# First layer's attention: shift and exponential of a group's scores in four pieces instead of six

**Profiler page.** One profiled execution on the slowest core, in us unless ns is written; L12 is line 12 of the kernel. 1 busy time (PEld: TensorE's weight loads), 2 busy tenths in 40 slices (PEclk: granted clock), 3 DMA queues, 4 the chain that ended last, 5 costly groups with the idle time before them and its releaser, 6 DMA issues. The chain is left out here.

```text
span 2294.6 us, 42019 instructions
## 1 busy us (share of the span) xinstructions
PE 1955.0 (85%) x15717; PEld 1376.8 (60%) x15717; DVE 1604.9 (70%) x3024; ACT 1225.3 (53%) x2073; POOL 925.6 (40%) x902
## 2 busy tenths in 40 slices
PE   3589999999999986799999975599999986957668
PEld 3356565565565554588887853378887873534445
DVE  3487777867777865688788878788888875533354
ACT  0256565565655642377777752277777762212222
POOL 0166665766657561376777632243333300000000
PEclk7699999999999997699999986699999997987879
DMA  1300000000000005555555403556444300015500
GB/s 48 81 14 14 14 14 27 13 14 13 14 26 1 1 0 142 43 125 149 137 133 131 111 27 89 38 135 170 114 118 115 84 2 1 0 47 129 129 1 7
DMA packets 82882, 141.65 MB, mean 62 GB/s; under 512 B 25488, under 2 KB 63464, under 8 KB 77964
## 3 DMA queue, kind: packets, MB, share of 16 engines
q1 hardware_dynamic: 78992, 122.53, 23.2%
q10 hardware_dynamic: 3708, 16.67, 2.8%
HBM read 111.43 MB, written 27.75 MB: 61 GB/s over the span
## 5 line engine op out<-in xcount | busy, mean ns | idle before, releaser
L956 DVE CUSTOM_DVE_ANT_0 attn_prob<-attn_score,heads_bias 100x1444 f32<-100x1444 f32 x256 | 425.3, 1661 | 145.5 <-PE attn_score L804 141.8
L901 ACT ACTIVATE attn_prob<-attn_prob,attn_nmax 100x1444 f32<-100x1444 f32 x256 | 383.8, 1499 | 82.1 <-DVE attn_nmax L956 72.7
L1176 POOL TENSOR_TENSOR attn_acc<-attn_acc,attn_z 121x400 f32<-121x400 f32 (+2 forms) x352 | 366.4, 1041 | 71.1 <-ACT attn_z L1337 23.9
L814 PEld LDWEIGHTS attn_ring<-k_ident,attn_prob 100*121 100x121 f32 (+1 forms) x3072 | 369.6, 188 | 24.7 <-issue 1.9
L1330 ACT ACTIVATE attn_z<-attn_score,attn_bias 121x400 f32<-121x400 f32 (+2 forms) x416 | 246.1, 592 | 258.4 <-PE attn_score L1213 255.3
L1213 PE MATMUL attn_score<-attn_Q,attn_kT 128*121 128x400 f32 (+2 forms) x832 | 357.7, 514 | 22.1 <-DVE attn_rm L1392 17.7
L814 PE MATMUL attn_ring<-k_ident,attn_prob 100*121 100x100 f32 (+1 forms) x3072 | 367.9, 270 | 0.0
L1224 PE MATMUL attn_av<-attn_z,attn_V 121*128 121x400 f32 (+2 forms) x832 | 354.7, 511 | 0.0
L1396 DVE SCALAR_TENSOR_TENSOR attn_rm<-attn_score,attn_bias,attn_rm 121x400 f32<-121x400 f32 (+2 forms) x384 | 242.4, 631 | 159.4 <-ACT attn_z L1330 154.8
L762 POOL TENSOR_TENSOR attn_pT<-attn_pT,heads_GT 121x400 f32<-121x400 f32 x192 | 197.1, 1040 | 122.1 <-ACT attn_pT L894 121.5
L1213 PEld LDWEIGHTS attn_score<-attn_Q,attn_kT 128*121 128x121 f32 (+2 forms) x832 | 153.0, 187 | 154.3 <-issue 63.7
(11 more groups left out here) (442 smaller groups left out, 2727.4 us busy)
## 6 DMA issues: line engine op xcount, KB each, us to landing
heads_stack<-k SPq DMA_DIRECT2D x192, 270.8 KB
k<-heads_kparts SPq DMA_DIRECT2D x16, 1083.0 KB, 4.4
heads_ctxT<-ctxT ACTq DMA_DIRECT2D x12, 722.0 KB, 7.7
attn_kT<-ctxT SPq DMA_DIRECT2D x10, 722.0 KB, 9.2
attn_V<-in_ctx SPq DMA_DIRECT2D x10, 665.5 KB
ctxT<-attn_ctxT SPq DMA_DIRECT2D x8, 722.0 KB, 3.3
attn_ctx<-in_ctx SPq DMA_DIRECT2D x8, 665.5 KB
heads_Q<-q SPq DMA_DIRECT2D x16, 225.0 KB
```

What stands on the lines that cost most here:

```text
L814: i_ = nc.tensor.transpose(ps[0:kc, x * T:(x + 1) * T], prob[:, s % NP, c0:c0 + kc], ident[0:T, 0:T])
L901: nc.scalar.activation(p, p, ACT.Exp, bias=nmax[:, n % 2, h:h + 1], scale=-1.0, accum_out=den[:, n % 2, h:h + 1]).then_inc(prob_ready, 1)
L956: v.tensor_tensor_reduce(prob[:, s % NP, :], s_ps[0:T, 0:S2], bias[n % 2][:], 1.0, FLT_MAX, ALU.add, ALU.min, nmax[:, n % 2, h:h + 1]).the ...
L1176: nc.gpsimd.tensor_tensor(a[0:kc, :], a[0:kc, :], zz[0:kc, c, :], ALU.add).then_inc(summed, 1)
```

**Starting point.**

| | before |
|---|---|
| median of three runs | 2294.57 us |
| profiled execution, its own time | 2296.34 us |
| its span | 2294.6 us |
| TensorE busy, whole span | 1955.0 us (85%) |
| VectorE busy | 1604.9 us (70%) |
| ScalarE busy | 1225.3 us (53%) |
| GpSimd busy | 925.6 us (40%) |
| first layer's attention, first copy of scores to last | 100.5 to 829.1 us |
| TensorE busy in 200 to 400 us and 400 to 600 us | 191.50 and 191.34 of 200 us each |

**Reference program.**

```python
x = x + jnp.tanh(g_xattn[0]) * _L0_xattn_ref(ctx_1024, _layernorm(x), mask_BxS2_bk0, g1, b1, g2, b2, Wq, Wkv, Wout)

def _L0_xattn_ref(x, latents, mask, ...):
    ...
    weight = jnp.einsum('bhld,bhnd->bhln', q * scale, k * scale)
    weight = jnp.where(full_mask[:, None, None, :], weight, neg)
    weight = jax.nn.softmax(weight.astype(jnp.float32), axis=-1)
    out = jnp.einsum('bhln,bhnd->bhld', weight, v)
    ...
    return out.reshape(b, l, heads * dim_head) @ Wout
```

**Patch.** The 13 chunks of a group are cut into four parts of 3, 3, 3 and 4 chunks, where they were six of 2, 2, 2, 2, 2 and 3. One VectorE instruction shifts a part, one ScalarE instruction takes its exponential. The slots follow from the number of parts: shifts stand behind the maxima of chunks 4 to 7, exponentials behind the copies of chunks 5 to 8. TensorE's value products and GpSimd's sums wait for the part that their chunk is in.

```diff
 G0, NCH0, R0 = 4, NC_CTX + 1, 3
-PARTS0 = [(0, 2), (2, 4), (4, 6), (6, 8), (8, 10), (10, 13)]
+PARTS0 = [(0, 3), (3, 6), (6, 9), (9, 13)]
 PART_OF0 = [p for p, (lo, hi) in enumerate(PARTS0) for _ in range(lo, hi)]
 NP0 = len(PARTS0)
```

**Predicted.** The prediction took TensorE to bound the stage, waiting chiefly for VectorE; 4 us gained in third groups and some 1 us in the last batch, less 0.8 us at the end, made about -4 us: 2290.5 us, range 2284 to 2298 us.

**After the run.** Slower: a run takes 1.0% more time than it did.

| | before | after |
|---|---|---|
| median of six runs each | 2294.85 us | 2319.12 us (2312.05 to 2326.53) |
| ratio, 95% interval | | 1.0101 (1.0075 to 1.0126) |
| profiled execution / its span | 2296.34 / 2294.6 us | 2323.64 / 2321.9 us |
| VectorE / ScalarE busy | 1604.9 / 1225.3 us | 1610.3 / 1213.1 us |

The account below looks back on a forecast made before the run.

Parts of the forecast that it names:

- A four-chunk shift: VectorE's shift of the four-chunk part in each group: 1.82 us, worked out from the slope over two sizes.
- two shifts and two exponentials fewer in each group: Over 32 groups: 8 us of VectorE and 12 us of ScalarE saved, nearly all of it off the path.
- with the last shift two slots earlier this maximum can start about 0.55 us sooner: Third group of a batch: the maximum of chunk 10, held back by the last shift, starts about 0.55 us sooner.
- three score banks: In slots 4 to 8, they should cover the 1 to 2 us by which longer pieces delay copies and maxima.
- 0.55 us times seven: The earlier maximum of chunk 10 in a batch's third group, counted seven times: 4 us gained.
- forecast to gain 1 us: The four groups of the last batch, with their derived weights, should give some 1 us.
- The strongest way to the other side: Banks fail to cover longer pieces, TensorE waits 0.5 us in each of 32 groups: about 2307 us; slower by over 0.5%: 0.05.
- The 0.8 us that a later first exponential was to cost at the end: First exponential ends 0.76 us later; matters once, at the end, where TensorE waits for GpSimd's sum: 0.8 us back.

**Why the prediction was wrong.**

What bounds the stage was read rightly. TensorE was said to bound it and to wait for VectorE once in each batch, at the first maximum behind the twelve `ln_apply` (VectorE's normalisation of the next batch's values, in the third of a batch's four groups). That is where the time moved: the third groups of seven batches went from 188.7 to 204.5 us in sum.

The sizes of the longer pieces were right. A four-chunk shift was worked out at 1.82 us and measured 1.81; two shifts and two exponentials fewer in each group were called nearly worthless beside TensorE, and in the first and second groups of seven batches they gave 0.5 us in all.

The step that failed: "with the last shift two slots earlier this maximum can start about 0.55 us sooner". Here a shift is VectorE's subtraction of the maximum from a part of the scores, and a slot is the turn of one of the group's 13 chunks, 0 to 12. Only VectorE's queue was moved in that argument. A delay of copies and maxima by 1 to 2 us was seen, but in slots 4 to 8 alone, and put at nothing because three score banks should cover it; that VectorE itself waits for the copies, with the `ln_apply` behind it, was left out. The exponentials move with the shifts, in ScalarE's queue, and the last of them had grown to 1.54 us and now stood ahead of the copies of chunks 9 and 10, which the maxima of these chunks wait for. The last shift did end 2.0 us sooner in the group (14.5 against 16.5 us), but VectorE then sat idle for 1.45 us for ScalarE's copy; the maximum of chunk 10 started at 17.4 instead of 16.5 us, and the `ln_apply` 0.92 us later instead of 0.5 us sooner. With this one exponential put behind the copy of chunk 10 and nothing else changed, they start 0.5 us sooner than before the change, and the kernel takes 2255.5 us against 2290.0 us for the kernel before (0.9853). This is the main cause of the slowdown: the position of the four-chunk exponential in ScalarE's queue, ahead of the copies of chunks 9 and 10.

The second fault is that a shift in time was priced at its own length, 0.55 us times seven. Here it was worth several times that in most batches, in either direction. The `ln_apply` started 16.5, 17.0 and 17.9 us into the group (exponential moved back, before the change, after it), and the group took 23.6, 27.1 and 29.6 us. The reason is GpSimd: from about 24 us into the group it runs its 1.26 us instructions on the values, and an `ln_apply` beside them takes 1.3 us or more instead of 0.33 us. After the change the last four each took about as long as one GpSimd instruction. The growth is not the same in every batch: the change lengthened the third group by 2.5 us in five of the seven, by 3.35 us in the first, and not at all in the second, where the `ln_apply` also started 0.9 us late but had made that up before GpSimd's long instructions began. With GpSimd held until all twelve were done, the same 0.92 us of lateness cost 0.42 us, and the change cost 8.0 us instead of 24.3. With 0.98 us of VectorE work put ahead of them in the kernel before, and nothing else changed, it cost 23 us. The Trainium skill, SBUF — State Buffer, section "Who interferes with whom", says that a VectorE `tensor_scalar` in a two-port mode and a GpSimd instruction take a shared pair of ports as an exclusive lock, the later one waiting for the whole of the other. On VectorE's side the trace agrees: four `ln_apply` in 5.6 us beside GpSimd instructions that follow each other every 1.3 us. GpSimd was not seen to wait in turn; its instructions kept their 1.26 us. No run shows in which mode the `ln_apply` ran.

The clock was not in the sum at all. Behind the third groups of 23.0 to 25.0 us, with the exponential moved back or with GpSimd held in the kernel before, the granted clock in the fourth group was 1.00 in all seven batches; in the kernel before it was 0.85 to 0.92 and after the change 0.84 to 0.92, so for part of the group it was at the lower level, 1.2 GHz. The fourth groups took 140.3 us in sum in the kernel with the exponential moved back, 153.4 before and 157.1 after. So the long waits before the change already went with a lower clock, and 13.1 us of what the moved exponential gave are there. Of the 23.3 us that the change cost between the starts of the first and the last group, 15.8 are the third groups, 3.7 the fourth groups, and 4.2 the last batch, the other groups giving 0.5 back. That the 3.7 us follow from the longer waits is not shown: with VectorE alone made late in the kernel before, the third groups were nearly as long in sum as after the change (203.5 against 204.5 us), and the fourth groups took 152.7 us, no more than before.

The last batch was forecast to gain 1 us; it lost 4.2 us. VectorE derives weights there from slot 9 on, behind the same late copies. Holding GpSimd did not change this (67.6 us), moving the exponential did (63.3 us).

The strongest way to the other side was named as TensorE waiting 0.5 us in each of 32 groups because three score banks do not cover the longer pieces, 2307 us. The measured 2319 us lie 12 us beyond even that, and for another reason: the first and second groups of the batches took 304.6 us before and 304.1 us after, so the banks did cover them.

The 0.8 us that a later first exponential was to cost at the end were right: from the last group's first shift to GpSimd's first sum of it the profiled executions took 1.96 us before and 2.71 us after, and from that sum to the last update 20.71 us in both. In all, the end of the attention took 3.6 us more (51.7 against 48.0 us from the last group's first maximum). The other 2.9 us went where the granted clock was 0.50 and 0.65 for 8 us after the change and 1.00 before it. Whether the change brought that about is not shown: in the six-part kernel with GpSimd held the clock fell there as well, and the end took 51.3 us.

**What to carry to other kernels.**

When the number of pieces of a step changes, go through every engine's queue and ask which instruction each new piece now stands ahead of; a longer piece off the critical path costs nothing until a copy that another engine waits for is queued behind it. A forecast of some tenths of a microsecond is not safe where the late engine next runs beside GpSimd instructions that block it: read from the timeline what those instructions do to its durations, and price the delay in whole instructions of the other engine, batch by batch, as the same delay can also cost nothing. In such a kernel the order of the queues was worth more than the count of instructions: the same four pieces gave 1.0% more or 1.5% less time, depending on one exponential's place.

**What the runs showed of the hardware.**

- The same VectorE `tensor_scalar` (121x128, f32) took 0.33 to 2.28 us. Its median over the 84 instructions of seven batches was 507 ns before, 1047 ns after the change, and 336 ns after it with GpSimd held. GpSimd's own 121x512 instructions hardly differed between these (medians of 1262 to 1268 ns).
- A VectorE later by 0.9 us gave a third group of 29.6 us instead of 27.1 us by either of two means: 29.61 us with ScalarE's longer exponential, 29.58 us with an added VectorE instruction, in five of seven batches. In the second batch it stayed at 27.4 us with both.
- The length of these groups did not follow TensorE's clock: the one at a granted clock of 1.00 took 29.62 us, those at 0.94 took 29.61 us.
- TensorE's granted clock was lower behind the long waits, but not in step with them. In the fourth group it was 1.00 in all batches of two kernels with third groups of 23.0 to 25.0 us, 0.90 to 1.00 behind 24.7 to 25.3 us (the kernel after with GpSimd held), 0.85 or 0.92 behind 25.7 to 27.4 us (the kernel before), and 0.84 to 0.92 behind 27.4 to 29.6 us (the kernel after, and the kernel before with VectorE made late).
